# Expert 0's up product in three fp32r passes, with its operands split on GpSimd, ScalarE and VectorE

## The edit

Expert 0's up product becomes three fp32r passes, like the others. ScalarE makes the high part of expert 0's up weights (behind the gamma copies) and of xs 0; GpSimd makes the weights' low part, 128x512, behind the powers that give rstd; VectorE makes the low part of xs 0. xs 1 goes from GpSimd to VectorE, and GpSimd makes xs e+2 and xs_lo e+1 in its loop where it made xs e+3 and xs_lo e+2. On VectorE the statistics of both token halves run before the first centring, and on TensorE the adapter's matmuls of both halves run before gamma.

```diff
...
                 nc.gpsimd.tensor_tensor(rstd[:, t:t + 1], moments[:, t, 1:2], neg_half[:, 0:1], ALU.pow).then_inc(s_rstd, 1)
             pool.wait_ge(s_coef, 2)
             pool.wait_ge(s_x2T, TT)
-            for e in (1, 2):
-                nc.gpsimd.tensor_tensor(by_batch(xs[:, e, :]), by_batch(x2T[:, :]), each_token(coef[:, e, :]),
-                                        ALU.mult).then_inc(s_xs_pool, 1)
-            for g in range(G - 4):
+            pool.wait_ge(s_whi0, 1)
+            nc.gpsimd.tensor_tensor(gu_lo[:, 0, 1, :], gu_raw[:, 0, 1, :], gu_hi[:, 0, 1, :].bitcast(F32),
+                                    ALU.subtract).then_inc(s_wlo0, 1)
+            for g in range(G - 2):
                 e, half = divmod(g, HALVES)
+                if g == 1:
+                    continue
                 pool.wait_ge(s_silu, g + 1)
                 pool.wait_ge(s_up, g + 1)
-                if half == 0 and e + 3 < EX:
-                    nc.gpsimd.tensor_tensor(by_batch(xs[:, e + 3, :]), by_batch(x2T[:, :]), each_token(coef[:, e + 3, :]),
+                if half == 0 and e + 2 < EX:
+                    nc.gpsimd.tensor_tensor(by_batch(xs[:, e + 2, :]), by_batch(x2T[:, :]), each_token(coef[:, e + 2, :]),
                                             ALU.mult).then_inc(s_xs_pool, 1)
                 elif half == 1:
-                    pool.wait_ge(s_xshi, e + 2)
-                    nc.gpsimd.tensor_tensor(xs_lo[:, e + 2, :], xs[:, e + 2, :], xs_hi[:, e + 2, :].bitcast(F32),
+                    pool.wait_ge(s_xshi, e + 1)
+                    nc.gpsimd.tensor_tensor(xs_lo[:, e + 1, :], xs[:, e + 1, :], xs_hi[:, e + 1, :].bitcast(F32),
                                             ALU.subtract).then_inc(s_xslo_pool, 1)
         @block.scalar
...
             def weight_high(e, m):
                 act.wait_ge(s_gu[e], 16)
-                if e > NW:
+                if e >= NW:
                     act.wait_ge(s_up, HALVES * (e - NW + 1))
                 nc.scalar.activation(gu_hi[:, e % NW, m, :], gu_raw[:, e, m, :], ACT.Copy).then_inc(s_whi, 1)
             def input_high(e):
-                act.wait_ge(s_xs_pool, e)
+                if e == 1:
+                    act.wait_ge(s_xs, 2)
+                else:
+                    act.wait_ge(s_xs_pool, e - 1)
                 nc.scalar.activation(xs_hi[:, e, :], xs[:, e, :], ACT.Copy).then_inc(s_xshi, 1)
             def down_high(e):
...
             for t in range(TT):
                 act.wait_ge(s_gamma_ps, t + 1)
                 nc.scalar.activation(gamma_tok[:, t, :], gamma_ps[t][:, 0:D], ACT.Copy).then_inc(s_gamma, 1)
+            act.wait_ge(s_gu[0], 16)
+            nc.scalar.activation(gu_hi[:, 0, 1, :], gu_raw[:, 0, 1, :], ACT.Copy).then_inc(s_whi0, 1)
             for t in range(TT):
                 act.wait_ge(s_x2T_ps, t + 1)
                 nc.scalar.activation(x2T[:, t * P:(t + 1) * P], x2T_ps[t][:, 0:P], ACT.Copy).then_inc(s_x2T, 1)
             act.wait_ge(s_x2T, TT)
             nc.scalar.activation(x2T_hi[:, :], x2T[:, :], ACT.Copy).then_inc(s_x2hi, 1)
+            act.wait_ge(s_xs, 1)
+            nc.scalar.activation(xs_hi[:, 0, :], xs[:, 0, :], ACT.Copy).then_inc(s_xshi0, 1)
             weight_high(1, 0)
             weight_high(1, 1)
+            input_high(1)
             silu_of(0)
-            input_high(1)
             silu_of(1)
-            input_high(2)
             weight_high(2, 0)
             weight_high(2, 1)
             for g in range(2, G):
...
                 e, half = divmod(g, HALVES)
                 if half == 1 and e + 1 in SPLIT_DOWN:
                     down_high(e + 1)
-                if half == 0 and e + 2 < EX:
-                    input_high(e + 2)
+                if half == 0 and e + 1 < EX:
+                    input_high(e + 1)
                 if e + 2 < EX:
                     weight_high(e + 2, half)
...
             dve.wait_ge(s_third, 2)
             normalise(0)
+            normalise(1)
             centre(0)
-            normalise(1)
             dve.wait_ge(s_ident, 1)
             diagonal(0)
             centre(1)
...
             dve.wait_ge(s_coef, 2)
             dve.wait_ge(s_x2T, TT)
-            nc.vector.tensor_tensor(by_batch(xs[:, 0, :]), by_batch(x2T[:, :]), each_token(coef[:, 0, :]), ALU.mult).then_inc(s_xs, 1)
+            for e in (0, 1):
+                nc.vector.tensor_tensor(by_batch(xs[:, e, :]), by_batch(x2T[:, :]), each_token(coef[:, e, :]),
+                                        ALU.mult).then_inc(s_xs, 1)
             dve.wait_ge(s_x2hi, 1)
             nc.vector.tensor_tensor(x2T_lo[:, :], x2T[:, :], x2T_hi[:, :].bitcast(F32), ALU.subtract).then_inc(s_x2lo, 1)
+            dve.wait_ge(s_xshi0, 1)
+            nc.vector.tensor_tensor(xs_lo[:, 0, :], xs[:, 0, :], xs_hi[:, 0, :].bitcast(F32), ALU.subtract).then_inc(s_xslo0, 1)
             weight_low(1, 0)
             weight_low(1, 1)
             input_low(1)
...
             def token_major(t):
                 nc.tensor.matmul(y_ps[t][:, 0:D], x_in[:, tok(t)], ident[:, :], start=True, stop=False)
-            def adapted(t):
-
-                for i in range(KA):
+            def adapted(t, units):
+
+                for i in units:
                     if i == 1:
                         pe.wait_ge(s_hid_mid, 1)
                     else:
...
                     if i == KA - 1:
                         pe.wait_ge(s_hid_b2, 1)
                     mm = nc.tensor.matmul(y_ps[t][:, 0:D], hid[:, i, tok(t)], w2_in[:, i, :], start=False, stop=i == KA - 1)
-                mm.then_inc(s_y, 1)
+                if i == KA - 1:
+                    mm.then_inc(s_y, 1)
             def gamma_of(t):
                 nc.tensor.matmul(gamma_ps[t][:, 0:D], onehot[:, tok(t)], tables_in[:, 1, :],
...
                 nc.tensor.matmul(x2T_ps[t][:, 0:P], centered[:, t, :], diag[:, t, :], start=False, stop=True).then_inc(s_x2T_ps, 1)
             token_major(0)
+            pe.wait_ge(s_w2, 16)
+            adapted(0, (0, 1))
             token_major(1)
-            pe.wait_ge(s_w2, 16)
-            adapted(0)
+            adapted(0, (2,))
+            adapted(1, (0, 1, 2))
             pe.wait_ge(s_tables, 16)
             pe.wait_ge(s_onehot, 1)
             gamma_of(0)
-            adapted(1)
             gamma_of(1)
             plus_beta(0)
             plus_beta(1)
...
                 for k in range(PAIR):
                     f = slice((half * PAIR + k) * P, (half * PAIR + k + 1) * P)
                     ps = up_bank(g, k)[:, k * N:(k + 1) * N]
-                    if e == 0:
-                        mm = nc.tensor.matmul(ps, gu_raw[:, e, 1, f], xs[:, e, :], start=True, stop=True)
-                    else:
-                        mm = three(ps, gu_hi[:, e % NW, 1, f], gu_lo[:, e % NW, 1, f], xs_hi[:, e, :], xs_lo[:, e, :])
+                    mm = three(ps, gu_hi[:, e % NW, 1, f], gu_lo[:, e % NW, 1, f], xs_hi[:, e, :], xs_lo[:, e, :])
                     if k == PAIR - 1 or g == G - 1:
                         mm.then_inc(s_up, 1)
...
             for t in range(TT):
                 pe.wait_ge(s_x2T, t + 1)
                 first_gates(t)
-            pe.wait_ge(s_xs, 1)
+            pe.wait_ge(s_wlo0, 1)
+            pe.wait_ge(s_xslo0, 1)
             up(0)
             up(1)
             for g in range(2, G):
...
```

More of the change, by code:

```diff
@@ L164, in adapter_moe @@
         s_xslo_pool = sem("s_xslo_pool")
+        s_whi0 = sem("s_whi0")
+        s_wlo0 = sem("s_wlo0")
+        s_xshi0 = sem("s_xshi0")
+        s_xslo0 = sem("s_xslo0")
         s_whi = sem("s_whi")
```

## What the kernel has to compute

```python
# x: (64, 32, 128); L0: adapter of language ids, 10 languages, hidden width 32
h = relu(einsum('bsh,bha->bsa', x, W1[ids]) + b1[ids])
y = x + einsum('bsa,bah->bsh', h, W2[ids]) + b2[ids]
x2 = x + (y - mean(y)) * rsqrt(var(y) + 1e-5) * gamma[ids] + beta[ids]
# L1: 8 experts (D=128, F=512), weighted by batch entry, and a shared expert
out_e = (silu(x2 @ Wg[e]) * (x2 @ Wu[e])) @ Wd[e]
shared = (silu(x2 @ Sg) * (x2 @ Su)) @ Sd
result = x2 + (1 - sg) * sum_e(p[b, e] * out_e) + sg * shared
```

## Baseline

| what | value |
|---|---|
| time, median of 3 (range) | 57.08 us (57.02 to 57.32) |
| the profiled execution: time, span of its slowest core | 56.67 us, 54.8 us |
| busy: TensorE matmuls, weight loads, VectorE, ScalarE, GpSimd | 93%, 86%, 74%, 62%, 27% of the span |
| chain that ended last | TensorE 93%, VectorE 1%, issue 1% |
| granted TensorE clock | 1.000 on all cores |
| first gates' weight loads begin | 11.65 us |
| up 4's first weight load, on the timeline | 20.63 us |

### One profiled run, no edit

One profiled execution on the slowest core, in us unless ns is written; L12 is line 12 of the kernel. 1 busy time (PEld: TensorE's weight loads), 2 busy tenths in 40 slices (PEclk: granted clock), 3 DMA queues, 4 the chain that ended last, 5 costly groups with the idle time before them and its releaser, 6 DMA issues.

```text
span 54.8 us, 1332 instructions; the slowest of 8 cores (54.1 to 54.8 us)
## 1 busy us (share of the span) xinstructions
PE 50.9 (93%) x370; PEld 47.1 (86%) x370; DVE 40.3 (74%) x77; ACT 33.9 (62%) x69; POOL 14.7 (27%) x28
## 2 busy tenths in 40 slices
PE   1999999999999999999999999999999999999900
PEld 1666799779889999999999999999999999999700
DVE  0205455729999995979799989999998898398330
ACT  0064152249997686397989867989949929564000
POOL 3820002509595260331413405405005000000000
PEclk9999999999999999999999999999999999999999
DMA  0399599997988999999511000000000000000002
GB/s 0 38 306 292 141 293 332 306 353 275 265 226 269 423 338 377 324 344 354 214 72 58 0 0 6 0 0 0 0 0 0 0 0 0 0 12 0 6 0 96
DMA packets 3051, 7.84 MB, mean 143 GB/s; under 512 B 346, under 2 KB 612, under 8 KB 3044
## 3 DMA queue, kind: packets, MB, share of 16 engines
q1 hardware_dynamic: 3024, 7.74, 45.7%
q10 hardware_dynamic: 20, 0.01, 0.1%
HBM read 7.62 MB, written 0.13 MB: 141 GB/s over the span
## 4 chain that ended last, share of the span: by engine, by line
PE 93%; DVE 1%; issue 1%; DVEq 0%
PE down_ps L576 11%; PE gate_ps L453 7%; PE up_ps L522 7%; PE gate_ps L522 7%; PE gate_ps L523 7%; PE gate_ps L524 7%; PE up_ps L524 7%; PE up_ps L523 7%; PE down_ps L522 5%; PE down_ps L524 5%; PE down_ps L523 5%; PE gate_ps L531 3%; PE up_ps L550 3%; PE gate_ps L460 3%; PE up_ps L490 2%; PE gate_ps L490 1%
## 5 line engine op out<-in xcount | busy, mean ns | idle before, releaser
L277 ACT ACTIVATE silu<-gate_ps 128x512 f32<-128x512 f32 x18 | 10.7, 596 | 6.3 <-PE gate_ps L524 6.2
L394 DVE TENSOR_TENSOR h<-up_ps,silu 128x512 f32<-128x512 f32 (+1 forms) x18 | 12.0, 673 | 3.2 <-ACT silu L277 2.8
L390 DVE TENSOR_TENSOR gu_lo<-gu_raw,gu_hi 128x512 fp32r<-128x512 f32 x16 | 11.6, 736 | 0.3
L522 PE MATMUL gate_ps<-x2T_hi,gu_hi 128*128 128x256 f32 x32 | 10.3, 323 | 0.0
L283 ACT ACTIVATE gu_hi<-gu_raw 128x512 fp32r<-128x512 f32 x16 | 9.7, 622 | 0.4 <-DMA gu_raw<-in_gate_up 0.4
L523 PE MATMUL gate_ps<-x2T_hi,gu_lo 128*128 128x256 f32 x32 | 9.0, 280 | 0.0
L524 PE MATMUL gate_ps<-x2T_lo,gu_hi 128*128 128x256 f32 x32 | 8.9, 279 | 0.0
L522 PE MATMUL up_ps<-xs_hi,gu_hi 128*128 128x256 f32 x31 | 8.8, 283 | 0.0
L524 PE MATMUL up_ps<-xs_lo,gu_hi 128*128 128x256 f32 x31 | 8.7, 281 | 0.0
L258 POOL TENSOR_TENSOR xs_lo<-xs,xs_hi 128x256 fp32r<-128x256 f32 x7 | 5.6, 794 | 11.7 <-ACT silu L277 11.7
L523 PE MATMUL up_ps<-xs_hi,gu_lo 128*128 128x256 f32 x31 | 8.7, 280 | 0.0
(11 more groups left out here) (95 smaller groups left out, 87.2 us busy)
## 6 DMA issues: line engine op xcount, KB each, us to landing
gu_raw<-in_gate_up SPq DMA_DIRECT2D x9, 512.0 KB, 13.5
dn_raw<-in_down SPq DMA_DIRECT2D x9, 256.0 KB, 15.0
small_in<-in_small SPq DMA_DIRECT2D x1, 329.5 KB, 3.4
w_in<-in_w SPq DMA_DIRECT2D x1, 192.0 KB, 3.5
outT<-result SPq DMA_DIRECT2D x1, 128.0 KB, 1.7
tables_in<-in_tables ACTq DMA_DIRECT2D x1, 10.0 KB
```

Of the source, the lines that this page charges most:

```text
L277: nc.scalar.activation(silu[:, g % NP, :], gate_ps[g % NP][:, :], ACT.Silu).then_inc(s_silu, 1)
L390: nc.vector.tensor_tensor(gu_lo[:, e % NW, m, :], gu_raw[:, e, m, :], gu_hi[:, e % NW, m, :].bitcast(F32), ALU.subtract).then_inc(s_wlo, 1)
L394: nc.vector.tensor_tensor(h[:, g % NH, cols], up_bank(g, k)[:, cols], silu[:, g % NP, cols], ALU.mult).then_inc(s_h, 1)
L522: nc.tensor.matmul(ps, a_hi, b_hi, start=first, stop=False)
```

## On the chip

Change in run time: +2.1%.

The changed kernel takes 58.25 us (median of six executions) against 57.0 us before: ratio 1.021, 95% interval 1.016 to 1.025. It is slower by about 1.2 us.

What follows compares the result with a forecast made beforehand. TensorE bounds from the second expert's up product, VectorE before it. That product starts at about 16.7 us, not 16.07; less 0.22 gained upstream leaves 0.4, plus 0.1 of stalls: 57.55 us, range 57.0 to 58.1.

Steps and rivals of the forecast that it cites:

- Where the kernel is bound: From the second expert's up product on, TensorE passes run gapless, so a delay reaches the end whole; ahead, VectorE sets pace.
- xs 1 (another 0.43): VectorE's chain to expert 0's up product: xs 1 behind xs 0 takes 0.43 us, xs_lo 0 being ready about 14.6 us.
- The saving on TensorE: Expert 0's up product: twelve fp32r passes take 1.40 us of weight loads in place of 1.60 as plain fp32, 0.2 saved.
- The gain upstream: Opening stage: with both statistics ahead of centring, x2T comes 0.2 to 0.25 us earlier, held by gamma copies and filler matmuls.
- GpSimd's shorter lead: Expert loop: xs_lo, made one expert ahead so far, now runs just before its use; small stalls, 0.1 us in all.
- The way to faster that it named: New VectorE and GpSimd subtractions at uncontended speed, statistics gain 0.5 us: up 2 earlier, 56.75 us; faster by over 0.5%: 0.11.

## Looking back

### Why the prediction missed

The prediction was 57.55 us, slower by 0.5 us, in a range that ended at 58.1; 58.25 was measured. The direction held and the size did not. Below, xs 0 and xs 1 are the layer's output times the gating weights of experts 0 and 1, two multiplications that the changed kernel runs one behind the other on VectorE; up 0 is expert 0's up product on TensorE, whose three passes need xs 0 split in two parts; a diag is one of VectorE's 128x128 diagonals of rstd in the opening stage.

- **Where the kernel is bound.** It said that from the second expert's up product on TensorE runs without a gap and a delay ahead of it reaches the end whole. It does, but for the two small stops named below: that product came 1.08 us later after xs 0, the stages behind gave nothing back, and with the delay taken away alone the time fell to 57.0 us.
- **The step that failed: "xs 1 (another 0.43)".** The chain to expert 0's up product was priced with xs 1 at the duration of xs 0, and GpSimd's subtraction was only compared with it as a second thing to wait for. In fact the two run on each other's time: xs 0 took 0.43 us, and xs 1, begun while GpSimd subtracted, 1.50, until 0.28 us after GpSimd had ended. The subtractions behind it then ran at 0.41 us each, less than the 0.67 and 0.6 to 0.8 expected. The kernel before already showed the collision: VectorE's 128x256 subtractions took 0.67 and 0.83 us beside GpSimd at 12.90 and 15.12, and 0.42 at 49.16, where GpSimd had nothing left to do. So the sum carried some of it by these two rows, but none for xs 1. In all, up 0 began 2.63 us after xs 0 in place of the 2.2 forecast, and the second expert's up 4.76 in place of 4.3.
- **The cause of the measured loss** is thus the place of GpSimd's 128x512 subtraction beside VectorE's multiplications. Left out alone (the low part of the weights set to zero, so that the product lacks this correction), it gave back 1.06 us of the 1.08 us lost between xs 0 and the second expert's up, and the kernel took 57.0 us; kept and moved behind VectorE's last diag, it let the kernel take 57.1 to 57.2 us; moved 0.5 us earlier still, right behind the powers, it held that diag for 1.32 us on seven of eight cores and the kernel took 57.7 to 58.1.
- The Trainium skill states such a lock in "SBUF — State Buffer", section "SBUF: two separate sides": VectorE and GpSimd share one pair of ports, a GpSimd operation that reads there and a VectorE operation with two inputs there (or any GpSimd operation and a VectorE operation in a two-port mode) exclude each other, and the one that starts first has the pair to its end: "the other fully blocks". The traces agree: 1.50 us against 0.42 for the same multiplication, which has two such inputs, and 1.32 against 0.28 for the diag; in which mode the diag ran no row shows.
- **The saving on TensorE** (0.2 us, 1.60 to 1.40) is real: the twelve passes took 1.42 us of weight loads (15.18 to 16.60). It buys nothing, since even without GpSimd's subtraction up 0 waits for VectorE's xs 1 and the two subtractions behind it (the low parts of the layer's output and of xs 0) and starts 1.58 us after xs 0, in place of 1.05 before and 1.24 in plain fp32 with the new opening order. The second expert's up then came 3.70 us after xs 0, against 3.67 in plain fp32.
- **The gain upstream** was put at 0.2 to 0.25 us and is 0.36: with the new order of the opening alone, put into the kernel before, xs 0 starts 3.45 us after the first statistics in place of 3.81. The late gamma copies did not hold it: VectorE began the first centring at 10.37 us, at the end of the second statistics, without idle time.
- **GpSimd's shorter lead** (the low part of each expert's xs, xs_lo, now made just before its use) was put at 0.1 us, and the stretch from the second expert's up to the last loses 0.14. Of this 0.12 fell on one up, whose xs_lo took 0.85 us beside a VectorE subtraction in place of 0.74. The lead alone does not set the size: with GpSimd's subtraction at the start left out the same loop lost 0.07 us, and with expert 0's up back in plain fp32 0.40, as GpSimd began one xs_lo there 0.34 us late.
- **A term that was missing: 0.33 us at the end.** The change adds two operations and a wait to VectorE's program. A gap of about 0.3 us in it stood behind VectorE's last subtraction for a down product (h_lo), which TensorE waits for, and now stands ahead of it. Two idle memsets and a met wait added to the kernel before, with its work unchanged, moved it in the same way and made that stretch 0.35 us longer, which fits a gap tied to a place in the instruction stream.
- The errors add up: 0.45 for xs 1, 0.33 for the end, 0.04 for the lead, less 0.14 of extra gain, is 0.68 us, which is the distance of 57.55 to 58.25 to within 0.02.

The way to faster that it named, both engines at uncontended speed, was measured by leaving GpSimd's subtraction out. The second expert's up did start earlier, 7.16 us after the first statistics in place of 7.49, though the statistics gave 0.36 us and not the 0.5 assumed; but the time was 57.0 us, no faster than before and not 56.75. Of the 0.36 us gained upstream, 0.32 went into the gap at the end.

### What to carry to other kernels

Before work is put on GpSimd, look at what VectorE runs in the same microseconds: an operation that collides ends only behind GpSimd's (here by 0.09 and 0.28 us), and the place of the GpSimd operation counts for more than its length. When a timeline row holds several instructions, ask for the shortest and the longest before taking a mean from it. And compare the end of both traces even when the change is at the start: a few added instructions can move a gap onto the path.

### What the runs showed of the hardware

- Which engine starts first decides, within 0.05 us: the last diag started 0.05 us ahead of GpSimd took 0.29 us, started 0.03 us behind it 1.32 us, in one execution on different cores. GpSimd's subtraction itself took 1.26 us with VectorE behind it, 1.35 with the diag under way, and 1.46 when it began beside xs 0.
- Not every VectorE operation is held: the product h, which reads one of its inputs from the accumulator up_ps, took 0.68 us in the changed kernel at 16.52, beside a GpSimd multiplication that ran from 16.31 to 17.08, and none of the seventeen 128x512 products took over 0.69.
- VectorE has a stop of 0.23 to 0.32 us, bound to no data that the profile shows, whose place moved when three idle instructions were added; here it cost 0.33 us by where it fell. With expert 0's up in plain fp32, where VectorE has one operation more than before and not two, none shows near the end, which took 3.03 to 3.05 us. What makes it was not shown. An 8 KB transfer of the instruction queue (q14 on the page) begins 0.8 to 1.3 us behind its start on every core that shows it, and 0.9 us behind the start of GpSimd's 0.34 us delay on cores 0, 3 and 6 of the kernel before and of the one with plain fp32; that suggests the loading of instructions, but no run tests it.
